# Workspace stage: two groups of TensorE work change places with their neighbours

## The edit

`scores(0, 0)` of unit n-1 is issued behind the turning of X and ahead of the logits of unit n, and the later call does the two quarters that are left before the turning of the top weights. `turn_att()`, which turns the attention weights, is issued ahead of `value_out(2)`.

```diff
@@ -2380,6 +2380,8 @@
                 for b in range(NB):
                     value_out(b)
             if f.exists():
+                if both:
+                    scores(0, 0)
                 n, i = f.n(), f.pair()
                 ft = claim(pe, f, U_LT)
                 reach(pe, xT_even_done, (n + 1) * NB // 2)
@@ -2397,7 +2399,7 @@
                     reach(pe, w.masked_v_done, B)
                 warm(10)
             if both:
-                scores(0, 2)
+                scores(1, 2)
             if u.exists() and not f.exists():
                 rows_first(0)
                 rows_first(1)
@@ -2444,8 +2446,8 @@
                 last.then_inc(handle_of(wr_filled), 1)
                 warm(6)
             if both:
+                turn_att()
                 value_out(2)
-                turn_att()
             if f.exists():
                 reach(pe, ws_post_done, n + 1)
                 ft = claim(pe, f, U_WST)
```

## What the kernel has to compute

```python
for _ in range(NB):                                   # NB = 2
    logits = _rms(x, norm_pre_w) @ compete_w.T + compete_b
    vals, idx = jax.lax.top_k(jnp.swapaxes(logits, 1, 2), k_eff)   # 4 of 128 tokens per slot
    wgt = jax.nn.softmax(vals, axis=-1)
    wx = x @ write_w.T + write_b
    gathered = jnp.take_along_axis(wx[:, None], idx[..., None], axis=2)
    ws = _rms(ws + jnp.einsum('bsk,bskd->bsd', wgt, gathered), norm_post_w)   # 16 slots x 512
    q = (x @ wq.T + bq).reshape(Bq, Lq, H, hd)
    kk = (ws @ wk.T + bk).reshape(Bq, S, H, hd)
    vv = (ws @ wv.T + bv).reshape(Bq, S, H, hd)
    att = jax.nn.softmax(jnp.einsum('blhd,bshd->bhls', q, kk) * scale, axis=-1)
    ctx = jnp.einsum('bhls,bshd->blhd', att, vv).reshape(Bq, Lq, Dd)
    x = _rms(x + ctx @ out_proj_w.T + out_proj_b, norm_post_w)
```

## Where the time went without the edit

| | |
|---|---|
| time, median of 3 runs | 537.84 us (537.27 to 537.91) |
| the profiled execution's own time | 537.24 us |
| its span, slowest core | 535.1 us |
| spans of the 8 cores | 528.9 to 535.1 us |
| mean granted TensorE clock | 0.984 to 0.997 |
| TensorE matmuls busy | 480.3 us, 90% |
| VectorE busy | 392.8 us, 73% |
| ScalarE busy | 331.1 us, 62% |
| GpSimd busy | 251.5 us, 47% |

### Profiler output for the unedited kernel

The page is one execution under the profiler, slowest core; times in us unless marked ns, Lnnn a source line. Parts: engine busy times, 40 slices in busy tenths (PEclk is TensorE's granted clock), DMA queues, the critical chain, the costliest instruction groups (busy, mean ns, idle before and its releaser), DMA issues. The chain is left out here.

```text
span 535.0 us, 9753 instructions; the slowest of 8 cores (528.9 to 535.1 us)
## 1 busy us (share of the span) xinstructions
PE 480.3 (90%) x3382; PEld 233.0 (44%) x3382; DVE 392.8 (73%) x667; ACT 331.1 (62%) x819; POOL 251.5 (47%) x306
## 2 busy tenths in 40 slices
PE   1888999999999999978898799999989999998994
PEld 0232222222222222338787555555553836556461
DVE  4798999888998888227797668778875557657584
ACT  3537676787777887976877558788851225243222
POOL 1986617199900674767861324646414012021252
PEclk9998999999999999998999899999999999999998
DMA  8499492739758343524001003647400000000022
GB/s 178 67 196 215 86 179 75 145 90 242 136 67 111 54 139 102 154 97 124 1 16 46 2 2 86 197 121 193 133 1 1 2 0 2 1 1 2 0 80 78
DMA packets 40697, 45.79 MB, mean 86 GB/s; under 512 B 7194, under 2 KB 27082, under 8 KB 40650
## 3 DMA queue, kind: packets, MB, share of 16 engines
q1 hardware_dynamic: 39598, 44.02, 37.1%
q10 hardware_dynamic: 1052, 1.16, 0.7%
HBM read 27.57 MB, written 6.42 MB: 64 GB/s over the span
## 5 line engine op out<-in xcount | busy, mean ns | idle before, releaser
L620 DVE TENSOR_REDUCE a_neg_max<-banks 128x2 f32<-128x1024 f32 x128 | 150.9, 1217 | 22.7 <-PE banks L797 21.9
L849 ACT ACTIVATE a_P<-banks 128x512 f32<-128x512 f32 x256 | 135.6, 609 | 46.4 <-PE banks L762 45.2
L762 PE MATMUL banks<-a_Q,a_K 98*128 98x512 bf16 x256 | 80.0, 385 | 1.6 <-ACT a_P L849 0.5
L797 PE MATMUL banks<-a_K,a_Q 96*128 96x512 bf16 x256 | 76.8, 385 | 2.4 <-DVE a_neg_max L620 2.2
L736 PE MATMUL banks<-a_P,a_V 128*32 128x512 f32 x512 | 68.2, 611 | 0.0
L762 PEld LDWEIGHTS banks<-a_Q,a_K 98*128 98x128 bf16 x256 | 20.9, 96 | 82.9 <-ACT a_P L849 50.5
L1802 ACT ACTIVATE c_P<-banks,c_bias 128x128 f32<-128x128 f32 x128 | 45.6, 374 | 2.5 <-DVE c_bias L1639 2.4
L580 POOL TENSOR_SCALAR x_res<-x_res 128x1024 f32<-128x1024 f32 x8 | 29.0, 3626 | 13.2 <-ACT x_res L879 12.8
L797 PEld LDWEIGHTS banks<-a_K,a_Q 96*128 96x128 bf16 x256 | 22.8, 99 | 27.7 <-issue 4.0
L1634 DVE TENSOR_REDUCE banks<-banks 128x4 f32<-128x512 f32 x32 | 22.2, 693 | 10.2 <-PE banks L1712 10.1
L1802 ACT ACTIVATION_READ_ACCUMULATOR c_P<-banks,c_bias 128x1 f32 x128 | 27.3, 213 | 0.0
(11 more groups left out here) (296 smaller groups left out, 1077.5 us busy)
## 6 DMA issues: line engine op xcount, KB each, us to landing
a_Q<-a_q_split SPq DMA_DIRECT2D x42, 128.0 KB, 5.6
a_K<-a_k_split SPq DMA_DIRECT2D x42, 128.0 KB, 7.1
w_first_in<-in_x_dram SPq DMA_DIRECT2D x14, 256.0 KB, 5.7
heads_out<-a_out_sb SPq DMA_DIRECT2D x13, 256.0 KB, 2.1
w_third_in<-in_ctxT_dram SPq DMA_DIRECT2D x8, 256.0 KB, 7.7
x_res<-in_w_upT_dram SPq DMA_DIRECT2D x4, 512.0 KB, 11.6
x_res<-in_w_downT_dram SPq DMA_DIRECT2D x4, 512.0 KB, 8.2
c_KD<-in_ctxT_dram SPq DMA_DIRECT2D x32, 64.0 KB, 3.2
```

Source lines behind the costliest of these rows:

```text
L620: dve.tensor_reduce(neg_max[:, p, 2 * u:2 * u + 2], max_ps[u % 2][:, :, :], AX.X, ALU.max, negate=True).then_inc(max_taken, 1)
L762: pe.matmul(ring(s, use_of(k))[:, :], K[i][:, h, n:n + 128], Q[i][:, h, :], start=True, stop=True).then_inc(scores_filled, 1)
L797: last = pe.matmul(max_ps[u % 2][:, j, :], Q[i][0:KROW, h, m:m + 128], K[i][0:KROW, h, :], start=True, stop=True)
L849: act.activation(P[p][j][:, part, :], ring(s, use_of(k))[:, :], ACT.Exp, scale=SCALE).then_inc(exp_done, 1)
```

## Forecast, written ahead of the run

In three shared steps TensorE was taken to idle 0.56 us for the first mixing product, awaiting ScalarE's copy. Terms of -1.5 and +0.15 gave about -1.3 us, hence 536.5 us, range 535.7 to 537.4.

## Timing with the edit

The edit hardly moved the run time (-0.36%).

The changed kernel takes 536.41 us, median of 7 runs (534.05 to 536.69), against 538.06 us, median of 7 runs, for the kernel before (537.27 to 538.62). The ratio is 0.9964 with a 95% interval of 0.9951 to 0.9977: faster by 0.36%, or by 1.2 to 2.6 us.

A forecast was written before the change was run, and what follows sets the result against it.

The forecast's parts named there:

- About 0.5 us comes off each step, 1.5 us in all: First mixing product in the three shared workspace steps: starts at once, near 437.0; about 0.5 us saved per step, 1.5 in all.
- The workspace's turning still ends near 436.93: TensorE ahead of the first mixing product: the swapped groups take the same time together, so this end stays near 436.93 us.
- The third values reach VectorE 0.6 us later, when it waits anyway: VectorE around the first mixing product: third values arrive about 0.6 us later, while it waits for that product anyway.
- The first move brings nothing, and costs up to 0.3 us: Score quarter (0.95 us) into the 1.03 us hole ahead of the second step's logits: no visible gain, cost 0 to 0.3.
- the sum: Whole kernel: -1.5 us from the earlier turning plus 0.15 for the moved scores, about -1.3 us, 0.25%.

## Afterwards

### Why the prediction was right, and what it missed

**The main cause.** Three steps of the workspace stage share TensorE between one unit's front half and the previous unit's back half. The kernel is faster because the attention weights are now turned ahead of value product 2. TensorE then computes that product while ScalarE copies the turned weights, and no longer stands idle 0.51 to 0.56 us in front of the first mixing product (`mix(0)`, which multiplies the values by the turned weights). It was the copy that this product waited for: in the second shared step of the kernel before, the copy ended at 467.91 us and the product started at 468.00, while the third values, which the profile names there, had been finished since 467.44. With this move alone the kernel took 536.25 us against 538.05, and its stretch of the workspace stage, counted from the first shared logits, was 104.04 us, exactly that of the whole change; before it was 105.85 us.

**"About 0.5 us comes off each step, 1.5 us in all."** The mechanism was as described, and the size was somewhat low: 0.65, 0.58 and 0.59 us, 1.82 in all. The idle time itself gave 0.57 us in the first step and 0.51 in the second. The other 0.06 to 0.08 us per step came from the load of the mixing product's weights. From that load to the projections it takes 1.05 to 1.07 us in every order that was run; with the changed order it begins 0.10 us ahead of the product, while the engine still turns the workspace, where before it began 0.03 us ahead, so the projections follow 0.96 us behind the product instead of 1.02. It isn't the idle time in front of the product that makes this difference: with value product 2 directly ahead of the mixing product there was none, but the load began together with the product, and the projections followed 1.05 us behind. By the Trainium skill, "TensorE: Matmul & The Clock Gate", section "Step-by-step: what each phase is for", weight loads are pulled ahead of matmuls in flight; the trace agrees here, with a load at 436.93 us for a product at 437.03 while the turning begun at 436.76 was under way.

**"The workspace's turning still ends near 436.93."** It held within 0.2 us: the two groups of TensorE work only changed places. On the changed kernel's trace that turning begins 12.69 us behind the logits and ends, by the modelled ends of the profile, at 13.13, against 12.59 and 12.97 before; the mixing product then follows at once, 12.96 us behind the logits.

**"The third values reach VectorE 0.6 us later, when it waits anyway."** Right: 0.59 us later, and VectorE still waited 0.51 us for the mixing product where it had waited 1.74.

**"The first move brings nothing, and costs up to 0.3 us."** This is the quarter of the scores that is issued ahead of the logits. It cost nothing that can be seen: the logits start 2.78 us behind the turning of X (2.79 before) in the first step and 3.17 us (3.17) in the second. The quarter of the scores fills a hole, and behind the logits TensorE waits for VectorE's top-four chain, where its idle time grew from 0.28 to 1.18 us. With the scores moved alone the time was 537.8 us against 538.05, ratio 0.999 with an interval from 0.9974 to 1.0005, and the stretch 105.87 us (105.85 before). The 0.15 us that the sum took off for it was another part of the shortfall.

**The sum.** 1.3 us were forecast; the stage got 1.82 us shorter and the time 1.65 us (538.06 to 536.41), or 0.36% by the ratio of 0.9964. The term with the misjudged size is the gain per step: the idle time was rounded down (1.5 us for 1.59), and the weight load that begins earlier, 0.21 us in all, wasn't counted. That the forecast of 536.5 us came within 0.1 us of the time is in part luck: it started from 537.84 us for the kernel before, the median of the first three runs, and the median of all seven is 0.22 us higher, which made up for most of the 0.3 us by which the change was underrated.

**Why the order matters and not only the early copy.** With the weights turned just as early but value product 2 put behind the turning of the workspace, the mixing product started 13.52 us behind the logits, as before (13.53), the stretch was 106.02 us (105.85 before), and the kernel took 539.1 us. TensorE then idled 0.40 us for VectorE, and had most of the value product still to do when the copy was finished (436.50 us, with the product running from 436.35 to 437.41).

**The limit of the first move.** With two quarters of the scores ahead of the logits the logits came 0.85 us later in the first step and 0.68 us in the others, all of it ended up in the stage (2.2 us), and the kernel took 539.73 us. On four cores the stage grew by 3.8 us, as the granted clock fell there as well. One quarter is free because the hole takes it up: three quarters last 2.84 us and two 1.95, so one is worth about 0.89 us, an estimate from these two rows, and the holes were 0.88, 1.03 and 1.03 us long.

### What to carry to other kernels

Where an engine runs its work in program order, look at each wait for another engine's copy or cast and ask which independent group stands just ahead of the instruction that feeds it: putting the feeder first and the group behind it hides the copy and adds no work. Check that the group's own consumer has slack, and that nothing else stands between the end of the copy and the work that wants it. Work that is moved out of a place where the engine afterwards waits for something else only lengthens that wait; such a move is free while it fits into the hole at its new place, and costs its full excess as soon as it doesn't.

### What the runs showed of the hardware

The granted clock can fall behind a longer idle time of TensorE. With two quarters of the scores ahead of the logits, TensorE idled 2.13 us in front of the turning of the top weights on each of the eight cores, and on four of them (1, 2, 3 and 6) the granted clock fell around that place: 0.50 between 430 and 432 us on core 3, where the first score quarter after it took 1.92 us instead of 1.06. The first step was 32.02 us long there and 30.45 on core 0, 1.57 us more, while core 0 kept 1.00 after the same idle time. With one quarter moved the idle time is 1.24 us and the granted clock of the slowest core stays at 1.00; in the five profiles in which this idle time is 1.24 us or less, the first steps of a profile's eight cores are of one length within 0.02 us. Why the clock fell on some cores and not on others isn't shown.

The work behind the mixing product started at a fixed distance from the load of its weights, and not from the product's own start: 1.05 to 1.07 us from the load of the mixing product's weights to the projections, in all three shared steps and in every order of the groups. The load began 0.10 us ahead of the product behind the turning of the workspace, 0.03 us ahead of it on an idle TensorE, and together with it behind a value product. Why it begins at different points isn't shown.
